# Graph attention's last tile: logits made by VectorE in the turned layout, for all four heads at once

**Profile.** How to read it: one execution, slowest core, us unless ns; L and a number is a source line. 1 busy time by engine, 2 the same in 40 slices (tenths; PEclk the granted TensorE clock), 3 DMA queues, 4 the chain that set the end, 5 groups by cost and what they waited for, 6 DMA issues and landing times. The chain is left out here.

```text
span 2164.0 us, 45562 instructions
## 1 busy us (share of the span) xinstructions
PE 1839.0 (85%) x17156; PEld 1415.8 (65%) x17157; DVE 1739.0 (80%) x1791; ACT 1194.1 (55%) x2204; POOL 115.7 (5%) x220
## 2 busy tenths in 40 slices
PE   3667676899798888888888988895999999799997
PEld 2666666544676766666667766774788888755655
DVE  5999998000899999999999999987688888687376
ACT  1566666001777767777777677765566666500202
POOL 4000000100000000000000000000000000011010
PEclk7999999999999999999999999985999999999999
DMA  4799999999044214431443044325255555299294
GB/s 116 220 267 265 268 266 265 248 272 263 2 124 125 63 62 123 124 80 44 124 123 99 26 123 123 94 64 122 62 122 121 121 121 152 94 376 405 78 406 168
DMA packets 483056, 341.89 MB, mean 158 GB/s; under 512 B 323176, under 2 KB 475008, under 8 KB 476336
## 3 DMA queue, kind: packets, MB, share of 16 engines
q1 hardware_dynamic: 478640, 337.64, 56.1%
q0 software_dynamic: 720, 1.77, 0.3%
q10 hardware_dynamic: 3632, 1.61, 0.3%
HBM read 214.05 MB, written 126.94 MB: 158 GB/s over the span
## 5 line engine op out<-in xcount | busy, mean ns | idle before, releaser
L1205 ACT ACTIVATE exponentials<-gr_ps,att_cols 128x256 f32<-128x256 f32 (+1 forms) x1300 | 484.5, 490 | 182.9 <-PE gr_ps L1004 181.2
L1004 PE MATMUL gr_ps<-ident,gr_r 128*128 128x128 f32 (+1 forms) x2500 | 368.8, 288 | 44.1 <-DVE gr_r L1437 43.3
L1037 PE MATMUL gr_ps<-exponentials,heads 128*33 128x128 f32 x4800 | 348.0, 283 | 33.2 <-DVE exponentials L1443 33.1
L1004 PEld LDWEIGHTS gr_ps<-ident,gr_r 128*128 128x128 f32 (+1 forms) x2500 | 276.6, 146 | 123.3 <-issue 107.3
L1443 DVE SCALAR_TENSOR_TENSOR exponentials<-exponentials,gr_count_t 128x3072 f32<-128x3072 f32 (+1 forms) x104 | 343.9, 3307 | 12.9 <-ACT exponentials L1205 12.6
L1405 DVE CUSTOM_DVE_ANT_0 gr_unread<-gr_src_rows,gr_closed 128x3125 bf16<-128x3125 f32 (+1 forms) x100 | 341.2, 3412 | 9.7 <-DVE gr_best_u L1405 5.1
L585 PE MATMUL bm_ps<-bm_hot 128*96 128x100 bf16 x4224 | 224.8, 211 | 97.9 <-DVE bm_hot L535 97.0
L1037 PEld LDWEIGHTS gr_ps<-exponentials,heads 128*33 128x33 f32 x4800 | 242.7, 114 | 98.9 <-issue 51.0
L585 PEld LDWEIGHTS bm_ps<-bm_hot 128*96 128x96 bf16 x4224 | 207.6, 125 | 115.5 <-DVE bm_hot L535 115.5
L619 ACT ACTIVATE bm_stage<-bm_ps 96x800 f32<-96x800 f32 x264 | 212.2, 831 | 111.6 <-PE bm_ps L585 90.7
L1437 DVE TENSOR_SCALAR gr_r<-gr_src_rows,gr_bounds_u 128x3125 f32<-128x3125 f32 (+1 forms) x100 | 187.9, 1919 | 9.3 <-DVE gr_bounds_u L1424 4.0
(11 more groups left out here) (322 smaller groups left out, 2006.0 us busy)
## 6 DMA issues: line engine op xcount, KB each, us to landing
adjacency<-bm_stage SPq DMA_DIRECT2D x264, 300.0 KB, 3.5
count_pair<-adjacency SPq DMA_DIRECT2D x37, 1600.0 KB, 8.6
count_more<-count_by_source SPq DMA_DIRECT2D x30, 1600.0 KB, 8.3
count_by_source<-gr_count_t SPq DMA_DIRECT2D x12, 3200.0 KB, 17.2
count_pair<-count_by_source SPq DMA_DIRECT2D x20, 1600.0 KB, 8.5
gr_src_rows<-adjacency SPq DMA_DIRECT2D x18, 1600.0 KB, 15.0
count_more<-adjacency SPq DMA_DIRECT2D x13, 1600.0 KB, 8.3
gr_count_t<-adjacency SPq DMA_DIRECT2D x5, 1600.0 KB, 15.1
```

The source lines that it names most:

```text
L1004: last = pe.transpose(ps[:, ring_bank(g, h, i), c:c + n], r[0:n, slot(g, h) + j, s * P:(s + 1) * P], k.ident[0:n, 0:n])
L1037: last = pe.matmul(ps[j * PAIR:j * PAIR + C + 1, 7, 0:rows(g)], heads[:, h, s, :], e[:, s, c:c + rows(g)], start=s == 0, stop=s == NT - 1, ...
L1205: last = act.activation(e[:, s, places(g, h)], ps[:, ring_bank(g, h, i), c:c + w], ACT.Exp, bias=cols[:, h, s:s + 1])
```

**Old kernel.**

| what | value |
|---|---|
| median of 3 runs | 2166.25 us (2165.61 to 2166.77) |
| profiled execution | 2165.73 us, span 2164.0 us |
| TensorE busy (PE) | 1839.0 us, 85% |
| VectorE busy (DVE) | 1739.0 us, 80% |
| ScalarE busy (ACT) | 1194.1 us, 55% |
| one `best` pass, L1405, mean | 3412 ns |
| exponentials, L1205, x1300 | 484.5 us busy, 182.9 us idle before them |
| turns of logits, L1004, x2500 | 368.8 us busy |

**Computes.**

```python
h = (x @ W).reshape(n, HEADS, C)
a_s = jnp.einsum('nhc,hc->nh', h, att_src)
a_d = jnp.einsum('nhc,hc->nh', h, att_dst)
e = jax.nn.leaky_relu(a_s[src] + a_d[dst], NEG_SLOPE)
m = jax.ops.segment_max(e, dst, num_segments=n)
p = jnp.exp(e - m[dst])
z = jax.ops.segment_sum(p, dst, num_segments=n)
alpha = p / (z[dst] + EPS_SOFTMAX)
msg = h[src] * alpha[:, :, None]
out = jax.ops.segment_sum(msg, dst, num_segments=n)
out = out.reshape(n, HEADS * C) + gat_bias
out = out + x @ skip_W + skip_b
mu = out.mean(-1, keepdims=True)
var = ((out - mu) ** 2).mean(-1, keepdims=True)
return (out - mu) * jax.lax.rsqrt(var + EPS_LN) * ln_g + ln_b
```

**Change tried.** In the last tile the logits are no longer made with targets on partitions and turned. TensorE turns the two bounds of each head, spread over 128 columns (`turn_level`), and VectorE makes the turned logits from the column of source values and the turned bounds, in two passes of 25 x 53 elements (`slope`); ScalarE takes the exponentials from SBUF. The logits and the exponentials of all four heads have places of their own, and so have the sums in PSUM (banks 7 to 4). The counts of the last tile are turned in other banks, ahead of the exponentials, and are copied out at once. The orders of the four engines in the last tile follow. In the first pair, the two additions of the identity are split, with the logits of head 2 between them. The core of the diff:

```diff
@@ -744,6 +744,8 @@
         TURNED = ((0, 12), (12, 25))
...
+        LAST_BANKS = ((4, 2, 0), (0, 1, 8))
+        LEVEL_BANKS = (3, 2)
...
@@ -757,6 +759,8 @@
...
         agg = r[:, 0, :]
+        logits = r[:].rearrange("p j c -> p (j c)")[:, 0:HEADS * NT * REST].rearrange(
...
         def places(g, h):
 
-            first = slot(g, h) * P
+            first = h * PAIR if is_super(g, LAST) else 0
             return slice(first, first + (REST if is_super(g, LAST) else WIDE))
...
         def last_bank(h):
 
-            return 7 - h % TWO
+            return 7 - h
+
+        def level_rows(h, which):
+
+            first = (which * TWO + h % TWO) * REST
+            return slice(first, first + REST)
 
         def rows_parts(h):
...
             def turn_piece(g, h, i):
                 u = g * HEADS + h
-                chained = is_super(g, LAST) and h > 0
                 if i == 0:
                     pe.wait_ge(ranged, u + 1)
-                    if not chained:
-                        need(pe, raised, u * PIECES)
+                    need(pe, raised, u * PIECES)
                     if h == 0:
                         pe.wait_ge(taken_n, g * 5 + width(g))
                     if h == 1:
                         pe.wait_ge(taken_n, counts_done(g))
-                if i >= RINGS or chained:
+                if i >= RINGS:
...
+                    for j in range(TWO):
                         c = s % BLOCKS * WIDE + j * P
-                        last = pe.transpose(ps[:, ring_bank(g, h, i), c:c + n], r[0:n, slot(g, h) + j, s * P:(s + 1) * P],
-                                            k.ident[0:n, 0:n])
+                        last = pe.transpose(ps[:, i % RINGS, c:c + P], r[:, j, s * P:(s + 1) * P], k.ident[:])
                 last.then_inc(turned, 1)
 
...
@@ -1072,6 +1066,8 @@
                         turn_piece(g, h, i)
                     if h == HEADS - 1:
                         first_counts(g + 1)
+                        if is_super(g, LAST - 1):
+                            turn_level(0)
                     if h == 0:
                         other_counts(g)
                     if before:
@@ -1086,8 +1082,10 @@
                     pe.wait_ge(weighed, u * 2 + 1)
                     if h == 0:
                         pe.wait_ge(drained, u)
-                    else:
-                        pe.wait_ge(kept, u + 1 - TWO)
+                    if h == 1:
+                        pe.wait_ge(kept, LAST * HEADS)
+                    if h == TWO:
+                        pe.wait_ge(taken_n, counts_done(LAST))
                 if first <= CUT < end:
                     pe.wait_ge(weighed, u * 2 + 2)
                 for s in range(first, end):
@@ -1096,25 +1094,35 @@
                 if end == NT:
                     last.then_inc(summed, 1)
 
+            def turn_level(pair):
+                pe.wait_ge(levelled, LAST * TWO + (pair + 1))
+                for h in range(TWO * pair, TWO * pair + TWO):
+                    for which in range(2):
+                        last = pe.transpose(ps[:, LEVEL_BANKS[pair], level_rows(h, which)],
+                                            bounds_u[0:REST, which, h, 0:1].to_broadcast([REST, P]),
+                                            k.ident[0:REST, 0:REST])
+                last.then_inc(level_turned, 1)
+
+            def turn_last_counts():
+                for bank, banks, s in LAST_BANKS:
+                    if bank == 0:
+                        pe.wait_ge(taken_n, LAST * 5 + 1)
+                    for i in range(banks * PER_BANK):
+                        c = i % PER_BANK * P
+                        b = CUT + s + i
+                        last = pe.transpose(ps[:, bank + i // PER_BANK, c:c + P], count[:, 0, b * P:(b + 1) * P], k.ident[:])
+                last.then_inc(turned_n, 1)
+                pe.transpose(ps[:, 1, 0:P], count[:, 0, 2 * CUT * P:NT * P], k.ident[:]).then_inc(turned_n, 1)
+
             def last_super():
-                g = LAST
-                for i in range(RINGS):
-                    turn_piece(g, 0, i)
+                turn_last_counts()
                 for i in range(RINGS, PIECES):
-                    gather_chunk(g - 1, HEADS - 1, i)
-                    turn_piece(g, 0, i)
-                other_counts(g)
-                join(g - 1, HEADS - 1)
-                last_counts(g)
-                for h in range(1, HEADS):
-                    for i in range(RINGS):
-                        turn_piece(g, h, i)
-                    gather_last(h - 1, 0, CUT)
-                    gather_last(h - 1, CUT, NT)
-                    for i in range(RINGS, PIECES):
-                        turn_piece(g, h, i)
-                gather_last(HEADS - 1, 0, CUT)
-                gather_last(HEADS - 1, CUT, NT)
+                    gather_chunk(LAST - 1, HEADS - 1, i)
+                join(LAST - 1, HEADS - 1)
+                turn_level(1)
+                for h in range(HEADS):
+                    gather_last(h, 0, CUT)
+                    gather_last(h, CUT, NT)
 
             def source_rows(h, n):
                 if h == 0:
...
+                    last = act.activation(count_t[:, first:first + banks * PER_BANK, 0:P],
+                                          ps[:, bank:bank + banks, :].rearrange("p b (s c) -> p (b s) c", c=P), ACT.Copy)
+                last.then_inc(taken_n, 1)
+                act.wait_ge(turned_n, counts_done(LAST))
+                act.activation(count_t[:, 2 * CUT, 0:P], ps[:, 1, 0:P], ACT.Copy).then_inc(taken_n, 1)
+
+            def power_last(h):
+                act.wait_ge(ranged, LAST * HEADS + (h + 1))
+                for first, end in ((0, CUT), (CUT, NT)):
+                    for s in range(first, end):
+                        last = act.activation(e[:, s, places(LAST, h)], logits[:, h, s, :], ACT.Exp, bias=cols[:, h, s:s + 1])
+                    last.then_inc(raised, 1)
+
             def last_super():
-                g = LAST
-                for i in range(PIECES):
-                    power(g, 0, i)
-                drain(g - 1, HEADS - 1)
-                take_counts(g, 1)
-                take_counts(g, 2)
-                keep(g - 1, HEADS - 1)
+                take_last_counts()
+                drain(LAST - 1, HEADS - 1)
+                power_last(0)
+                keep(LAST - 1, HEADS - 1)
                 for h in range(1, HEADS):
-                    for i in range(PIECES):
-                        power(g, h, i)
-                    keep_last(h - 1)
-                keep_last(HEADS - 1)
+                    power_last(h)
+                for h in range(HEADS):
+                    keep_last(h)
 
             def keep_rows(h, n):
...
@@ -1455,11 +1473,29 @@
                     dve.wait_ge(taken_n, counts_done(g))
                 weigh(g, h, CUT, NT)
 
-            def add_own(g):
-                for j in range(TWO):
-                    dve.wait_ge(loaded[j], g * 16 + 16)
-                    own = count[:, j, (g * TWO + j) * P:(g * TWO + j + 1) * P]
-                    dve.tensor_tensor(own, own, k.ident[:], ALU.add).then_inc(looped, 1)
+            def slope(h):
+                out = logits[:, h]
+                own, floor_row = (ps[:, LEVEL_BANKS[h // TWO], level_rows(h, which)].unsqueeze(1).to_broadcast([P, NT, REST])
+                                  for which in (1, 0))
+                dve.wait_ge(level_turned, h // TWO + 1)
+                dve.scalar_tensor_tensor(out, cols[:, h, :].unsqueeze(2).to_broadcast([P, NT, REST]), 4.0, own, ALU.mult,
+                                         ALU.add).then_inc(sloped, 1)
+                dve.wait_ge(sloped, h + 1)
+                dve.tensor_tensor(out, out, floor_row, ALU.max).then_inc(ranged, 1)
+
+            def weigh_last(h):
+                done = LAST * HEADS * PIECES + 2 * h
+                dve.wait_ge(raised, done + 1)
+                if h == 0:
+                    dve.wait_ge(taken_n, counts_done(LAST))
+                weigh(LAST, h, 0, CUT)
+                dve.wait_ge(raised, done + 2)
+                weigh(LAST, h, CUT, NT)
+
+            def add_own(g, j):
+                dve.wait_ge(loaded[j], g * 16 + 16)
+                own = count[:, j, (g * TWO + j) * P:(g * TWO + j + 1) * P]
+                dve.tensor_tensor(own, own, k.ident[:], ALU.add).then_inc(looped, 1)
 
             def first_super():
                 for h in range(TWO):
@@ -1476,8 +1512,9 @@
                 best(0, 3, 1)
                 level(0, 1)
                 weigh_first(0, 1)
-                add_own(1)
+                add_own(1, 0)
                 span(0, 2)
+                add_own(1, 1)
                 weigh_rest(0, 1)
                 best(1, 0, 0)
                 weigh_first(0, 2)
...
@@ -1535,27 +1572,24 @@
             with dve.Fori(1, LAST - 1) as g:
                 super_tile(g)
             super_tile(LAST - 1)
-            span(LAST, 0)
             weigh_rest(LAST - 1, HEADS - 1)
+            slope(0)
```

(86 more changed lines are left out.)

**Estimate beforehand.** TensorE was taken to bound both stretches, waiting for VectorE's logits in the first pair and gathering last in the last tile. First pair 3.0 us less, last tile no gain: 2163.2 us, range 2159.6 to 2167.2.

**Outcome.** New time over old: 0.9966, so close to no change.

The kernel after took 2158.94 us (median of 7 runs, 2158.30 to 2160.28), the kernel before 2166.25 us: 7.31 us less, ratio 0.9966, interval 0.9956 to 0.9976. The profiled execution has a span of 2156.5 us against 2164.0 us.

What follows compares the result with a forecast made beforehand.

Steps and rivals of the forecast that it cites:

- The first pair, predicted 3.0 us: First pair of tiles: head 2's logits between the identity additions let TensorE go on about 2.5 us earlier; 3.0 us counted.
- What follows should simply shift: After the first pair of tiles: later work was to move earlier unchanged, keeping the 3.0 us counted.
- The last tile, predicted no gain: Last tile of graph attention: its end was taken as 1473, against 1473.1 for the last copy before, so no gain.
- the added term: Last tile's first gather: slowed after TensorE stood nearly idle some 13 us, adding 1.5 to 3 us, end 1472.3 to 1473.8.
- the forecast's marks: Last tile: VectorE starts at 1429.4, TensorE gathers from about 1452, four gathers at 4.7 us end at 1470.8.
- The transposes removed were replaced by VectorE work and a late gathering: Last tile: 100 transposes go, but VectorE passes and gathers starting only at about 1452 were to leave no gain.
- TensorE stays at half pace through all four gathers, 2180 us: Last tile, strongest way to be slower: 18.8 us more, about 2180 us; chance of slower by over 0.2%: 0.16.
- VectorE's work: Last tile's logits: two passes of 1,325 elements per head, 1.5 us a pass, 3.2 us a head with its wait.

**Why the prediction was wrong.**

The prediction was 3 us less, all of it from the first pair, and nothing from the last tile; its range ended at 2159.6 us, and the kernel took 2158.94 us, 7.31 us less. The cause of the 7.31 us is two separate gains of about equal size: with the first pair's order alone the kernel took 2162.72 us (3.69 us less than the 2166.41 us of the kernel before beside it, interval 1.5 to 5.4), with the last tile's part alone 2162.85 us (3.56 us less, interval 1.7 to 5.6). The first is TensorE's wait of 2.48 us for VectorE, which is gone. The second is 63 transposes that no longer stand between TensorE's gathers (the sums over the sources, one for each head): from the first gather on that saves 9.2 us, and gathers that start later give 5.7 us of it back.

- **The first pair, predicted 3.0 us: right in mechanism and nearly in size.** VectorE made head 2's logits while the load was still under way; TensorE's 24 transposes began at 614.37 instead of 617.05 and took 2.84 us instead of 4.32, at a granted clock of 1.00, where before it had been 0.50 from 617 to 620. By the third pair the kernel with this part alone was 3.2 us ahead, and still was at the last tile.
- **"What follows should simply shift": not quite.** In the profiled run after, 3.0 us at the second pair had shrunk to 1.7 by the third: the second pair's first transposes follow a wait of 4.1 us in every run, and stayed at the low clock for longer there (5.38 us, against 4.36 before). With the same code up to the last tile, and 75 transposes put back in it, the profiled run kept 3.3 us.
- **The last tile, predicted no gain: wrong, and this is the step that failed.** The sum took 4.7 us for a gather as its time at the full clock and added 1.5 to 3 us for a slow first gather after a wait. But the row it came from, at 1453.39 in the kernel before, lies in a stretch with a granted clock of 0.50: the slowness was in it already. After, the four gathers took 18.21 us in all at the same 0.50, and the added term was zero. At 1.00 a gather matmul starts 49 ns after the one before it and not 90: the kernel before shows both in its first gather, and with wide matmuls mixed into the gathers of the kernel after, which kept the clock at 1.00, it was 49 ns again. Four gathers at the full clock would be about 10 us, an estimate from 200 x 49 ns, and not 18.8. The duration had been taken without the granted clock of its stretch. Without the added term the forecast's marks end 2.3 us earlier than before; the remaining 1.2 us of the 3.54 us come from gathers that began 0.8 us sooner than forecast and took 0.5 us less.
- **"The transposes removed were replaced by VectorE work and a late gathering": half right.** The gathering did start later: 23.41 us after the last tile's level, the first small VectorE instruction for its bounds, instead of 17.73 (the forecast's marks make 24.2). That start was set by VectorE, for whose weighing TensorE waited 3.93 us. But from there the last copy came after 18.25 us instead of 27.47, because 63 transposes had stood between the gathers, at 3.66 us for 25. 9.22 less 5.68 is the 3.54 us won. The test: 75 transposes put back between the gathers made the last tile 8.96 us longer.
- **"TensorE stays at half pace through all four gathers, 2180 us": the condition came true, the price did not.** Half pace (0.50 through all 18.21 us) was what the kernel before had paid as well, so it could not add 18.8 us.
- **VectorE's work was sized well.** A pass of 1,325 elements took 1.53 us (estimate 1.5), with one operand broadcast from PSUM; two passes with the wait between them took 3.0 to 3.1 us (estimate 3.2).

The next layer's beginning was 2.30 us shorter in the profiled run after (43.21 us against 45.51). The runs do not tie this to the change: with the last tile's part alone the same code took 45.95 us there, with both parts and wide matmuls added 45.86 us, with both parts and 75 transposes put back 43.23 us. Each kernel was profiled once, so what decides between the two values is not shown.

**What to carry to other kernels.**

Read the granted clock of the very stretch from which a duration is taken, before adding a term for a slow clock: a duration measured at 0.50 holds that term already. Where one engine's chain ends a stretch, subtract its own removed work and add its later start; the other engines entered here only through that start (VectorE set it), and not after it. When two parts of a change lie 800 us apart, size each from its own marks, and expect marks after a wait of TensorE to scatter between runs of the same code: here by 1.5 us at the third pair and by up to 2.7 us in the next layer.

**What the runs showed of the hardware.**

- **Busy and still at the low clock.** In the kernel after TensorE was busy in all of 1456 to 1460, with 48 matmuls of 33 columns, at 0.50; with 48 matmuls of 400 columns ahead of the gathers and one more for every eight of theirs, it was granted 1.00 all through. In the kernel before the clock fell from 1.00 to 0.50 inside the first gather, at about 1446.2, and TensorE had worked without a gap from 1444.65 on. The Trainium skill, in "TensorE: Matmul & The Clock Gate", Part 1, says that the default state is throttled and activity releases it. The trace agrees on two levels, 1.00 and 0.50, but being busy was not enough here, and the measurement decides.
- **The clock is worth a factor of 1.8 to these small matmuls.** With 53 weight columns and 33 moving columns in f32, they start 49 ns apart at 1.00 and 90 ns apart at 0.50. One wide matmul put between them cost 0.39 us, so keeping the clock up this way took 9.4 us and gave 8.2 us back.
- **The same code met the clock's rise at different moments.** In the next layer, 13 transposes ahead of the copy of the turned rows took 1.58 us in the run after, at a granted clock of 1.00, and 2.63 us with the last tile's part alone, at 0.50 until 1515.5:

```profile
1509.07 1.58 PE L1740 MATMUL ar_ps<-ident,X 128*128 128x128 f32 x13
1510.69 1.89 DVE L2020 COPY XT<-ar_ps 128x1664 f32<-128x1664 f32 x1 [1.97 <-PE ar_ps L1740]
```

```profile
1514.16 2.63 PE L1740 MATMUL ar_ps<-ident,X 128*128 128x128 f32 x13
1516.83 1.89 DVE L2020 COPY XT<-ar_ps 128x1664 f32<-128x1664 f32 x1 [3.74 <-PE ar_ps L1740]
```

  The Trainium skill, in "TensorE: Matmul & The Clock Gate", Part 1, says that the gate's observation runs freely and does not begin with the kernel, so that the change falls differently from run to run. These runs fit that without proving it: six profiles, one of each kernel, show either 43.2 us or 45.4 to 46.0 us from the last copy to the turned rows, and of the four with the new last tile two show the one and two the other.
- **Exponentials of 53 columns.** With the logits in SBUF one took 233 ns (25 in 5.83 us), where with the logits in PSUM it had been 204 ns (13 in 2.65 us). VectorE waited 0.20 us for them ahead of its last weighing, and the end did not hang on either.
